# Choices from shifted logits, another order for expert 0's unit, and a rebuilt similarity chain in a single-core four-layer GNN and MoE kernel

**Profiler page.** The page is one execution under the profiler, slowest core; times in us unless marked ns, Lnnn a source line. Parts: engine busy times, 40 slices in busy tenths (PEclk is TensorE's granted clock), DMA queues, the critical chain, the costliest instruction groups (busy, mean ns, idle before and its releaser), DMA issues. The chain is left out here.

```text
span 307.0 us, 4561 instructions
## 1 busy us (share of the span) xinstructions
PE 281.6 (92%) x1674; PEld 186.6 (61%) x1674; DVE 149.8 (49%) x475; ACT 64.0 (21%) x157; POOL 21.9 (7%) x61
## 2 busy tenths in 40 slices
PE   7888777799999999999999979999889989999995
PEld 6455466268536959734444763976766774555951
DVE  5997647842224323305445486534693514406521
ACT  2100246132013212302221000330440030100300
POOL 1500113000000000000000031102100201102000
PEclk9999999999999999999999999999999999999999
DMA  6799900799970694929897640000000032000001
GB/s 214 255 401 343 184 0 2 286 391 394 351 258 0 196 384 155 394 74 390 311 390 275 129 149 0 2 0 3 1 0 2 0 81 92 0 0 0 2 0 68
DMA packets 29635, 47.44 MB, mean 155 GB/s; under 512 B 11983, under 2 KB 12565, under 8 KB 29613
## 3 DMA queue, kind: packets, MB, share of 16 engines
q1 hardware_dynamic: 29612, 47.14, 44.6%
HBM read 46.61 MB, written 0.52 MB: 154 GB/s over the span
## 5 line engine op out<-in xcount | busy, mean ns | idle before, releaser
L774 DVE SCALAR_TENSOR_TENSOR y_lo<-PS,w_slot,y_hi 128x512 fp32r<-128x512 f32 x8 | 6.0, 751 | 38.7 <-ACT y_hi L1128 38.7
L1254 PE MATMUL PS<-ones 128*128 128x128 f32 x166 | 22.2, 291 | 2.1 <-POOL ident L421 2.1
L1254 PEld LDWEIGHTS PS<-ones 128*128 128x128 f32 x166 | 21.3, 205 | 3.1 <-POOL ident L421 2.1
L982 ACT ACTIVATE xnT<-PS 128x512 f32<-128x512 f32 x14 | 8.4, 597 | 69.2 <-PE PS L1199 69.2
L1416 PE MATMUL PS<-hot_dw,hot_sr 128*128 128x512 f32 x64 | 21.2, 440 | 1.2 <-DVE hot_dw L729 1.2
L1396 PEld LDWEIGHTS PS<-gathT,ring 128*128 128x128 f32 x192 | 21.9, 192 | 0.3
L1396 PE MATMUL PS<-gathT,ring 128*128 128x128 f32 x192 | 21.9, 275 | 0.0
L428 POOL TENSOR_SCALAR rstd<-mv 128x1 f32<-128x1 f32 x16 | 3.6, 222 | 250.6 <-DVE mv L494 250.6
L1522 PE MATMUL PS<-ring,hid 128*128 128x512 f32 x48 | 21.1, 592 | 0.0
L726 DVE TENSOR_SCALAR hot_sr<-iota,edge_f 128x256 fp32r<-128x256 bf16 x32 | 11.1, 347 | 20.0 <-PE PS L1416 19.8
L1471 PE MATMUL PS<-ring,gathT 128*32 128x512 f32 x160 | 18.2, 595 | 0.4 <-DVE plan L705 0.4
(11 more groups left out here) (290 smaller groups left out, 466.7 us busy)
## 6 DMA issues: line engine op xcount, KB each, us to landing
ring<-in_L_ffn_we_dram SPq DMA_DIRECT2D x16, 2048.0 KB, 13.4
ring<-in_L_ffn_W_dram SPq DMA_DIRECT2D x2, 1024.0 KB, 12.5
ring<-in_L_ffn_W_dram SPq DMA_DIRECT2D x8, 256.0 KB, 4.4
ring<-in_L_gnn_W_dram SPq DMA_DIRECT2D x1, 2048.0 KB, 10.5
be_now<-in_L_ffn_be_dram SPq DMA_DIRECT2D x20, 64.0 KB, 2.3
ring<-in_L_gnn_W_dram SPq DMA_DIRECT2D x1, 1024.0 KB, 6.2
w1g<-in_L_gnn_weight_dram SPq DMA_DIRECT2D x1, 1024.0 KB, 13.8
ring<-in_L_ffn_We_dram SPq DMA_DIRECT2D x4, 256.0 KB, 3.3
```

Of the source, the lines that this page charges most:

```text
L1254: mm(PS[:, bank, 0:P], ones[:], ones[:], start=True, stop=True)
```

**Starting point.**

| | before |
|---|---|
| median of 3 runs | 309.4 us (308.71 to 310.65) |
| profiled execution, its own time | 308.75 us |
| its span | 307.0 us |
| TensorE matmul busy | 281.6 us (92%) |
| VectorE busy | 149.8 us (49%) |
| ScalarE busy | 64.0 us (21%) |
| GpSimd busy | 21.9 us (7%) |
| granted TensorE clock | 1.0, at the upper level (2.4 GHz), throughout |

**Computes.**

```python
# F0: expert choice of layer 0 (8 experts, H = 1024)
gate_logits = relu(xf @ gw1 + gb1) @ gw2 + gb2
gate_weights = softmax(gate_logits)
top_w, top_idx = top_k(gate_weights, 2)
top_w = softmax(top_w)
for e in range(8):
    h = gelu(xf @ we1[e] + be1[e]); y = h @ we2[e] + be2[e]
    out = out + combine[:, e:e + 1] * y
# G1: support = segment_sum(edge_weight * x[src], dst); out = support @ weight + bias
# F1, F3: top 2 of softmax(logits), 8 experts of 64 hidden units each
# G2: smoothing by similarity, 10 steps
xn = x * rsqrt(maximum(sum(x * x, axis=1), 1e-12))
sim_e = where(row == col, 0, sum(xn[row] * xn[col]))
sup = edge_val * exp(sim_e / (2 * exp(sigma) ** 2))
denom = b + segment_sum(sup, row) * a + a
for _ in range(10): out = (x * b + (A @ out + out) * a) / denom
# F2: one expert of 16 for the whole graph
scores = softmax(mean(x, axis=0) @ Wg + bg); idx = argmax(scores)
x = x + scores[idx] * (xn @ We[idx] + be[idx])
```

**Change tried.** Choices: `choose` subtracts the row's maximum from the logits (floored at -87) and takes the indices of the two largest from these, not from the softmax. The exponentials take the shifted logits and have no bias. In F1 and F3 the weights are one product of exponentials, reciprocal and the mask of chosen experts. In F0 the weights of both tiles are computed together, after the plan; the low parts of `xn` are computed on VectorE and no longer on GpSimd; the exponential of the gap and the load of the gelu table come after the first gathered tokens on ScalarE. Unit 0 has no edge group in front and three behind, its picks are turned ahead into another PSUM bank, its weights are picked after its hidden rows are turned, and five `keep_warm` calls stand ahead of that turn. In G2 the row norms come from the variances, the diagonal is added to the edge weights in G1, the similarity matrix is computed in three pieces, `keep_warm` there is 8 calls for 12, and `step1` is computed on ScalarE. In F2 the expert's index is taken from the logits' maximum. The waits and counts of semaphores that go with this are left out below.

```diff
-UNITS = [Unit(0, False, (0, 0), 0, (0, 0), (0,), (64,), 2, 1),
+UNITS = [Unit(0, False, (0, 0), 0, (0, 0), (0,), (64,), 0, 3),
...
-        WARM = {'F2d': 11, 'F0c': 8, 'F0a': 2, 'F0b': 4, 'G0': 8, 'G1a': 13, 'cwT': 5, 'G2a': 12, 'G2b': 8, 'F2a': 6, 'F2b': 7, 'G3': 2}
+        WARM = {'F2d': 11, 'F0c': 8, 'F0a': 2, 'F0d': 5, 'F0b': 4, 'G0': 8, 'G1a': 13, 'cwT': 5, 'G2a': 8, 'G2b': 8, 'F2a': 6, 'F2b': 7, 'G3': 2}
 
         TR, OUT, SMALL, HID0, HT, HID = 0, 2, 4, 4, 5, 6
         YB, GB = 6, 7
+
+        def turned_in(i):
+            return TR + 1 if i == 0 else YB
...
-            for t in range(NT):
-                pool.wait_ge(sig("F0_parts"), 1 + 2 * t)
-                g.tensor_tensor(xn_lo[:, t, :], xn[:, t, :], xn_hi[:, t, :].bitcast(F32),
-                                ALU.subtract).then_inc(sig("F0_parts"), 1)
...
-            pool.wait_ge(sig("G2_sumsq"), NT)
-            g.tensor_scalar(rs[:], sm[:], NORM_FLOOR, None, ALU.max).then_inc(sig("G2_floored"), 1)
-            pool.wait_ge(sig("G2_floored"), 1)
+            pool.wait_ge(sig("G2_sumsq"), 1)
             g.tensor_tensor(rs[:], rs[:], neg_half[:], ALU.pow).then_inc(sig("G2_rnorm"), 1)
...
-            def choose(s, t, bias, softmax_of_two):
+            def choose(s, t, bias):
 
                 dve.wait_ge(*at(s, "logits", t + 1))
                 of = PS[:, SMALL + t, 0:EXPERTS]
                 else:
                     done(v.tensor_tensor(lg[:, t, 0:EXPERTS], of, bias[:], ALU.add))
                 done(v.max(mx[:, t, :], lg[:, t, 0:EXPERTS]))
-                v.tensor_scalar(neg_m[:, t:t + 1], mx[:, t, 0:1], -1.0, None, ALU.mult).then_inc(sig("neg_m"), 1)
+                v.tensor_scalar(low[:, t, :], lg[:, t, 0:EXPERTS], mx[:, t, 0:1], LEAST, ALU.subtract,
+                                ALU.max).then_inc(sig("shifted"), 1)
+                done(v.tensor_scalar(m2[:, t, :], mx[:, t, :], mx[:, t, 0:1], LEAST, ALU.subtract, ALU.max))
+                dve.wait_ge(*at(s, "shifted", t + 1))
+                done(v.max_index(ix[:, t, :], m2[:, t, :], low[:, t, :]))
+                done(v.tensor_copy(ixf[:, t, :], ix[:, t, 0:2]))
+                done(v.tensor_scalar(chosen[:, t, :], iota8[:], ixf[:, t, 0:1], None, ALU.is_equal))
+                v.scalar_tensor_tensor(chosen[:, t, :], in0=iota8[:], scalar=ixf[:, t, 1:2], in1=chosen[:, t, :],
+                                       op0=ALU.is_equal, op1=ALU.add).then_inc(sig("chosen"), 1)
+
+            def weigh_gap():
+
+                dve.wait_ge(*at("F0", "exp", NT))
+                done(v.reciprocal(rs[:], sm[:]))
+                for t in range(NT):
+                    ins = v.tensor_scalar(sw[:, t, :], ex[:, t, 0:EXPERTS], rs[:, t:t + 1], None, ALU.mult)
+                done(ins)
+                for t in range(NT):
+                    ins = v.max(m2[:, t, :], sw[:, t, :])
+                done(ins)
+                v.tensor_tensor(gap[:].unsqueeze(2), m2[:, :, 1:2], m2[:, :, 0:1], ALU.subtract).then_inc(sig("F0_gap"), 1)
+
+            def weigh_two():
+
+                dve.wait_ge(sig("F0_gap_exp"), 1)
+                done(v.tensor_scalar(pw[:, :, 0:1], gap[:].unsqueeze(2), 1.0, None, ALU.add))
+                done(v.reciprocal(pw[:, :, 0:1], pw[:, :, 0:1]))
+                done(v.tensor_tensor(pw[:, :, 1:2], pw[:, :, 0:1], gap[:].unsqueeze(2), ALU.mult))
+                for t in range(NT):
+                    v.tensor_scalar(cwa[:, t, :], iota8[:], ixf[:, t, 0:1], pw[:, t, 0:1], ALU.is_equal, ALU.mult)
+                    ins = v.tensor_scalar(cwb[:, t, :], iota8[:], ixf[:, t, 1:2], pw[:, t, 1:2], ALU.is_equal, ALU.mult)
+                done(ins)
+                for t in range(NT):
+                    v.tensor_tensor(cw[:, t, :], cwa[:, t, :], cwb[:, t, :], ALU.add).then_inc(sig("cw"), 1)
+
+            def top2(s, t, bias):
+                choose(s, t, bias)
                 dve.wait_ge(*at(s, "exp", t + 1))
                 done(v.reciprocal(rs[:, t:t + 1], sm[:, t:t + 1]))
-                done(v.tensor_scalar(sw[:, t, :], ex[:, t, 0:EXPERTS], rs[:, t:t + 1], None, ALU.mult))
-                done(v.max(m2[:, t, :], sw[:, t, :]))
...
-                choose(s, t, bias, False)
-                weigh(t, False)
+                dve.wait_ge(*at(s, "chosen", t + 1))
+                v.scalar_tensor_tensor(cw[:, t, :], in0=ex[:, t, 0:EXPERTS], scalar=rs[:, t:t + 1], in1=chosen[:, t, :],
+                                       op0=ALU.mult, op1=ALU.mult).then_inc(sig("cw"), 1)
...
+            for t in range(NT):
+                dve.wait_ge(sig("F0_parts"), 1 + 2 * t)
+                v.tensor_tensor(xn_lo[:, t, :], xn[:, t, :], xn_hi[:, t, :].bitcast(F32),
+                                ALU.subtract).then_inc(sig("F0_parts"), 1)
...
-            for t in range(NT):
-                weigh(t, True)
-            dve.wait_ge(*at("F0", "cw", NT))
-            done(v.tensor_copy(cw_parts[:, :, 0, :], cw[:]))
-            done(v.tensor_tensor(cw_left[:], cw[:], cw_parts[:, :, 0, :], ALU.subtract))
-            done(v.tensor_copy(cw_parts[:, :, 1, :], cw_left[:]))
-            v.tensor_tensor(cw_parts[:, :, 2, :], cw_left[:], cw_parts[:, :, 1, :], ALU.subtract).then_inc(sig("F0_cw_parts"), 1)
+            weigh_gap()
+            dve.wait_ge(sig("F0_plan"), 1)
+            pick_tokens(UNITS[1])
+            weigh_two()
+
+            def part_weights():
+
+                dve.wait_ge(*at("F0", "cw", NT))
+                done(v.tensor_copy(cw_parts[:, :, 0, :], cw[:]))
+                done(v.tensor_tensor(cw_left[:], cw[:], cw_parts[:, :, 0, :], ALU.subtract))
+                done(v.tensor_copy(cw_parts[:, :, 1, :], cw_left[:]))
+                v.tensor_tensor(cw_parts[:, :, 2, :], cw_left[:], cw_parts[:, :, 1, :], ALU.subtract).then_inc(sig("F0_cw_parts"), 1)
...
+                    part_weights()
                     for t in range(NT):
...
-            pick_tokens(UNITS[1])
-            weighted(UNITS[0].front)
...
-                v.tensor_copy(wgtT[:, t, :], PS[:, 7, t * N:(t + 1) * N]).then_inc(sig("wgtT"), 1)
+                diag, rest = slice(t * P, (t + 1) * P), slice((1 - t) * P, (2 - t) * P)
+                v.tensor_tensor(wgt[:, t, diag], wgt[:, t, diag], ident[:], ALU.add)
+                v.tensor_tensor(wgtT[:, t, diag], PS[:, 7, t * N:(t + 1) * N][:, diag], ident[:], ALU.add)
+                v.tensor_copy(wgtT[:, t, rest], PS[:, 7, t * N:(t + 1) * N][:, rest]).then_inc(sig("wgtT"), 1)
...
-                norm_tile("G2", t)
-
-
-            dve.wait_ge(*at("G2", "xn", NT))
-            for t in range(NT):
-                v.tensor_tensor_reduce(out=cur[:, t, :], in0=xn[:, t, :], in1=xn[:, t, :], scale=1.0, scalar=0.0,
-                                       op0=ALU.mult, op1=ALU.add, accum_out=sm[:, t:t + 1]).then_inc(sig("G2_sumsq"), 1)
+                row_stats(t)
+                if t:
+                    dve.wait_ge(*at("G2", "var", NT))
+                    done(v.tensor_scalar(sm[:].unsqueeze(2), mv[:, :, 1:2], LN_EPS, None, ALU.add))
+                    done(v.reciprocal(sm[:], sm[:]))
+                    done(v.tensor_tensor(rs[:].unsqueeze(2), mv[:, :, 1:2], sm[:].unsqueeze(2), ALU.mult))
+                    v.tensor_scalar(rs[:], rs[:], float(D), NORM_FLOOR, ALU.mult, ALU.max).then_inc(sig("G2_sumsq"), 1)
+                normalise("G2", t)
+
 
             dve.wait_ge(sig("G2_rnorm"), 1)
             for t in range(NT):
             for t in range(NT):
 
                 dve.wait_ge(sig("G2_simexp"), t + 1)
-                v.tensor_tensor_reduce(out=loop[:, t, :], in0=wgt[:, t, :], in1=sup[:, t, :], scale=1.0,
-                                       scalar=0.0, op0=ALU.mult, op1=ALU.add, accum_out=norm[:, t:t + 1])
-                ins = v.tensor_tensor(loopT[:, t, :], wgtT[:, t, :], sup[:, t, :], ALU.mult)
+                ins = v.tensor_tensor_reduce(out=loop[:, t, :], in0=wgt[:, t, :], in1=sup[:, t, :], scale=1.0,
+                                             scalar=0.0, op0=ALU.mult, op1=ALU.add, accum_out=norm[:, t:t + 1])
+                if t == 0:
+                    v.tensor_tensor(loopT[:, 0, :], wgtT[:, 0, :], sup[:, 0, :], ALU.mult).then_inc(sig("G2_loopT"), 1)
             done(ins)
-            for t in range(NT):
-                v.tensor_tensor(loop[:, t, t * P:(t + 1) * P], loop[:, t, t * P:(t + 1) * P], ident[:],
...
-            done(v.tensor_scalar(norm[:], norm[:], sc[:, 0:1], sc[:, 0:1], ALU.mult, ALU.add))
-            done(v.tensor_scalar(norm[:], norm[:], sc[:, 1:2], None, ALU.add))
+            done(v.tensor_scalar(norm[:], norm[:], sc[:, 0:1], sc[:, 1:2], ALU.mult, ALU.add))
             done(v.reciprocal(norm[:], norm[:]))
+            v.tensor_scalar(norm_a[:], norm[:], sc[:, 0:1], None, ALU.mult).then_inc(sig("G2_norm_a"), 1)
             for t in range(NT):
                 v.tensor_scalar(norm_diag[:, t, :], ident[:], norm[:, t:t + 1], None, ALU.mult).then_inc(sig("G2_inv_diag"), 1)
```

(102 more changed lines are left out.)

21 lines of the change are left out of this document (1 added, 20 removed).

**Effect.** Change in run time: -1.6%.

The changed kernel takes 304.72 us (median of 4, 304.38 to 305.98) against 309.25 us (308.71 to 310.65): ratio 0.9843, 95% interval 0.9812 to 0.9875. The forecast was 306.6 us with a range down to 304.9.

The account below looks back on a forecast made before the run. A chain of small handovers, with TensorE waiting for VectorE's choice, row norms or expert data, was taken as the bound. 1.8 (to unit 1's start) + 0.7 + 0.4 = 2.9 us gave 306.5; predicted 306.6 us, 8 in 10 304.9 to 308.9.

Parts of the forecast that it names:

- F0's choice: Second tile's mask in F0: indices from shifted logits take the softmax steps off the path, removing TensorE's 2.1 us wait.
- G2: Fewer warm matmuls, earlier norms and similarity block, and no wait for `norm_diag`: together 0.7 us won.
- F2: Expert's index comes about 1.2 us earlier, `be_sel` stops bounding the residual and TensorE's matmuls then do: 0.4 us won.
- unit 0: Edge matmuls' 1.00 us table wait moves behind; queued VectorE work, `keep_warm` calls and later picks cost: 0.3 us lost.
- The other side: Unit 0's ScalarE queue and VectorE tables delay the second projection over 3 us, G2's transposes cost 1 us: 310.5 us.
- F1 and F3: The cut choice there hides behind the hidden-layer matmuls: nothing won.
- the last similarity block: In G2, norms come about 2 us earlier, but this block only 0.4 us.
- the wait for `norm_diag`: In G2, this 0.61 us wait goes as the diagonal additions and `step1` leave VectorE.
- the wait for `be_sel`: In F2, `be_sel`, whose products ended at 257.69, stops bounding the residual; TensorE's matmuls then do: 0.4 us.
- the later transposes of G2: In G2, a risk within the 310.5 us case: later transposes cost 1 us.

Follow-up runs that it names:

- the last two experiments: Changed kernel with F2's index from the softmax again, 305.91 us; changed kernel with unit 0 in its old order, 306.96 us.

**Why the kernel came out faster than forecast.**

The kernel gained 4.5 us by its medians (309.25 to 304.72 us) and 4.1 us in the spans of the profiled executions (307.0 to 302.9 us); 2.9 us were summed. The main cause of the gain is F0's choice, 2.05 us; G2 gave 1.48, F2 0.82, unit 0 0.38 us, and 0.6 us went the other way at the program's start and end, which also differ between kernels with the same instructions there. What made it faster than forecast are three terms of the sum: G2 gave 0.8 us more, unit 0 0.7 us more and F2 0.4 us more than was put down. The step that failed outright is unit 0. Some of the difference lies in the starting point: the sum was taken from a median of 309.4 us, 0.65 us above the profiled execution of 308.75 us, while the changed kernel's median and profiled execution are 304.72 and 304.73 us.

- **F0's choice: forecast 2.1 us, measured 2.05 us.** The second tile's mask of chosen experts went from 4.53 to 2.48 us behind its logit matmuls. Two mechanisms share it. With the indices taken from the softmax again and GpSimd idle it took 3.35 us, so the shorter chain is 0.87 us. Of the other 1.18 us, 1.09 us are the scaling of 8 columns, which took 1.32 us beside GpSimd's subtraction and 0.23 us without it. With GpSimd's subtraction put back beside the short chain it took 3.78 us: the shifting of the logits stood 0.79 us and a cast 0.90 us, each until one of GpSimd's 1.27 us operations ended. So neither part alone would have given 2 us. The forecast saw the scaling's 1.32 us beside GpSimd, but gave the whole gain to the steps that leave the path. With GpSimd's subtraction in place these alone win 0.75 us (4.53 to 3.78); the size came right only because the subtraction left GpSimd in the same change. The Trainium skill says in "SBUF — State Buffer", section "SBUF: two separate sides", that VectorE and GpSimd share one pair of ports, taken as an exclusive lock for a whole instruction, and "the other fully blocks"; by that rule both stretched operations had to end with GpSimd's, and the trace agrees (47.38 and 48.72 us against about 47.35 and 48.69 us). The Trainium skill's page "VectorE: DVE Perf Modes", section "Mode 2×_2P — use both read ports for one tensor", names float32 `tensor_scalar` and `tensor_copy` within SBUF as the ones that use both ports, and not operations with an operand in PSUM; the trace agrees with 0.17 us for the sum from PSUM and 1.32 us for the scaling of 8 columns, but a `tensor_scalar` of one column beside GpSimd took 0.15 us and was not held.
- **Unit 0: forecast 0.3 us lost, measured 0.38 us won.** This step failed. It charged about 1.2 us for five calls of warm matmuls (filler whose result nobody uses) and set the later picks and weights against the edge groups' wait. The fillers take that long, 1.28 us, but they ran from 56.24 us and were out of TensorE's way by 57.5 us, when the hidden rows came from ScalarE; the weight load behind them had still stood 0.23 us idle. They filled a wait. In place of a cost the runs showed a gain: the hidden rows are turned 5.23 us behind the first expert matmul where it was 7.19 us, 1.96 us earlier, as the edge groups no longer wait for their tables ahead of them (1.00 us) nor hold VectorE back from the rows' bias; 1.58 us of that go again, as the two edge groups come later and the next gather waits 0.53 us for its picks. With the old order back in the changed kernel, unit 0 took 15.83 us where the changed kernel takes 13.69 us. 1.01 us of the difference go with the order, in which TensorE waits 1.8 us in all for edge tables, and 1.13 us with a fall of its clock behind those waits, seen in the one execution that was profiled. In the old order the weights, whose scaling and maximum now stand behind the plan, cost 0.63 us; in the changed kernel VectorE stands idle for 0.34 us just ahead of the hidden rows' bias, so they hold nothing up there. The other side, that longer queues on ScalarE and VectorE hold the second projection up by over 3 us, did not come: it starts 8.61 us behind the first expert matmul and not 9.92 us.
- **F1 and F3: forecast nothing, measured nothing.** The stretch from unit 1 to G2, with F1 in it, took 143.91 and 143.88 us; from G3's first transpose to F3's last group of matmuls it was 39.11 and 39.10 us. The shorter choice there is hidden behind the hidden-layer matmuls, as forecast.
- **G2: forecast 0.7 us, measured 1.48 us.** The mechanisms were right, and both terms of the sum were too small. That the last similarity block comes earlier was put at 0.4 us and the wait for `norm_diag` at 0.61 us, and the sum of 1.0 was then told as 0.7. Measured: the transposes that follow the similarity matmuls came 0.64 us earlier from G2's start (8.77 to 8.13 us), and the part behind them won 0.84 us, which came back as 0.85 us when the diagonal and `step1` were put back on VectorE. The idle column had shown 0.61 us since a matmul's end in the profile is modelled; from the first warm matmul to the `norm_diag` matmul it is 2.56 us with the wait and 1.78 us without, 0.78 us. The early norms are what the new order of TensorE needs: with them late again G2 took 13.49 us, next to the 13.59 us of before, since the new order puts their matmuls ahead of the second part of the similarity block; up to the transposes it took 9.51 us, against 8.77 us in the old order. What early norms would win in the old order was not run.
- **F2: forecast 0.4 us, measured 0.82 us.** The step named the wait for `be_sel` and gave the other no price: the expert's matmuls had also waited 0.42 us for their weights, which the earlier index removes as well. They start 6.20 us behind the logit matmuls and not 6.64 (0.44 us), and from there to G3 it is 7.86 and not 8.24 us (0.38 us). With the index taken from the softmax again both waits returned, 1.19 us in all, of which 0.38 us are a later arrival of `be_sel` in that one execution.

The range ended at 304.9 us, 0.2 us above what was measured: the terms for G2 and F2 were put too low and the one for unit 0 had the wrong sign. The fear that the later transposes of G2 would cost 1 us did not come true either: they start 0.76 us later from G2's start (3.36 to 4.12 us), and the similarity block still ends earlier, since half of its first row was computed ahead.

**What to carry to other kernels.**

Cut both timelines at the same matmuls and subtract start from start; an idle column behind a modelled end hid more than a quarter of one gain here (0.61 us shown, 0.85 us won). Before you charge filler work, find what the engine would wait for in its place: filler in front of a late operand was free here. Whether it also kept the clock up is not shown, as no run took out the filler alone. When a short operation takes five times its usual time (1.32 us for 0.23 us here), look for what GpSimd does in that moment before you shorten the chain around it.

**What the runs showed of the hardware.**

A float32 VectorE operation of 8 columns, 0.23 us alone, took 0.79 and 1.32 us beside a GpSimd subtraction, and a cast of 2 columns 0.90 us where it takes 0.17 us alone. A maximum of 8 columns, a reciprocal of one column and a sum from PSUM beside it took 0.16 to 0.17 us, a `tensor_scalar` of one column 0.15 us, and the search for the indices 0.09 and 0.16 us.

TensorE's granted clock fell in F2 in four of the eight profiled executions: with F0's indices from the softmax, with GpSimd's subtraction back, with the norms from the rows, and with unit 0 in its old order. The first of these has the same instructions in F2 as the changed kernel, whose profiled execution kept its clock. This is it by stages:

```profile
243.00:245.00 2.00, 1.14 (x11) 0.97 (x8) 0.67 (x6) 0.60 (x2) 0.00 (x0) 1.00 0.00 0
245.00:247.00 2.00, 1.98 (x13) 1.99 (x14) 0.57 (x3) 1.52 (x4) 0.00 (x0) 0.72 0.17 46
247.00:249.00 2.00, 2.00 (x12) 2.00 (x11) 0.00 (x0) 1.19 (x2) 0.00 (x0) 0.50 0.96 297
```

TensorE was busy for 1.14 us of 2 while it waited for the logits' maximum, and then worked at the lower level, 1.2 GHz, until after 249 us; the expert's matmuls started 7.85 us behind the logit matmuls where it was 6.20 us in the changed kernel's own profile. Of the changed kernel's four executions one had a mean clock of 0.994 (305.98 us), which is the mean of two of those profiled executions, though no trace shows where it fell, and three ran at 1.0 (304.38 to 304.73 us). Of the 16 executions of the kernel before that ran beside the last two experiments 11 were below 1.0 (0.983 to 0.994), and their median, 309.49 us, lies 0.9 us above the fastest, 308.56 us. All seven executions with unit 0's old order were below 1.0. Why one execution keeps its clock there and the next does not is open; no run was made on it.
